# Zero-padded bias rows and last chunk, two buffers of turned probabilities, and the next normalisation batch by batch

**Profile.** The page is one execution under the profiler, slowest core; times in us unless marked ns, Lnnn a source line. Parts: engine busy times, 40 slices in busy tenths (PEclk is TensorE's granted clock), DMA queues, the critical chain, the costliest instruction groups (busy, mean ns, idle before and its releaser), DMA issues. The chain is left out here.

```text
span 946.9 us, 16710 instructions
## 1 busy us (share of the span) xinstructions
PE 880.7 (93%) x5373; PEld 514.4 (54%) x5373; DVE 766.2 (81%) x1813; ACT 600.0 (63%) x1410; POOL 672.3 (71%) x831
## 2 busy tenths in 40 slices
PE   6998999999999999999999998998996898879998
PEld 4654555555565555556555555653553444434555
DVE  6868898898899898998898997897889959873322
ACT  5788878767877877788666787474342455425221
POOL 3668889989999999999899888785564521365331
PEclk9999999999999999999999999997997999989999
DMA  9556556634443434453343445500681003500001
GB/s 325 183 121 148 123 106 135 126 63 85 79 74 73 85 70 72 84 80 75 70 74 68 84 79 150 147 23 12 138 153 39 1 0 90 89 23 1 23 22 44
DMA packets 223401, 81.33 MB, mean 86 GB/s; under 512 B 215716, under 2 KB 215896, under 8 KB 222424
## 3 DMA queue, kind: packets, MB, share of 16 engines
q1 hardware_dynamic: 223320, 80.33, 39.3%
HBM read 25.74 MB, written 2.12 MB: 29 GB/s over the span
## 5 line engine op out<-in xcount | busy, mean ns | idle before, releaser
L982 POOL TENSOR_TENSOR parts<-prob,parts 128x512 f16<-128x512 f32 (+3 forms) x256 | 247.2, 985 | 13.6 <-ACT parts L1168 3.6
L976 POOL TENSOR_SCALAR prob<-prob,sinv 128x512 f32<-128x512 f32 (+3 forms) x256 | 155.0, 605 | 64.8 <-DVE sinv L1513 44.5
L1177 ACT ACTIVATE prob<-prob,smin 128x512 f32<-128x512 f32 (+3 forms) x256 | 140.5, 550 | 49.7 <-DVE smin L1494 49.4
L1168 ACT ACTIVATE parts<-prob 128x512 f16<-128x512 f32 (+3 forms) x256 | 119.9, 468 | 60.6 <-POOL prob L976 49.4
L1494 DVE CUSTOM_DVE_ANT_0 prob<-bank,alibi 128x512 f32<-128x512 f32 (+3 forms) x256 | 111.0, 486 | 16.2 <-PE bank L99 10.8
L1899 PE MATMUL bank<-turned,v_hi 128*128 128x128 f16 (+3 forms) x512 | 103.6, 302 | 9.8 <-DMA turned<-parts 9.6
L99 PE MATMUL bank<-hT_hi,wqk_hi 128*128 128x512 f16 x256 | 97.6, 381 | 0.4 <-DVE hT_lo L538 0.2
L99 PE MATMUL bank<-hT_lo,wqk_hi 128*128 128x512 f16 x256 | 97.5, 381 | 0.0
L99 PE MATMUL bank<-hT_hi,wqk_lo 128*128 128x512 f16 x256 | 97.5, 381 | 0.0
L1409 DVE SCALAR_TENSOR_TENSOR q_lo<-bank,bcol,q_hi 128x512 f16<-128x512 f32 x64 | 47.9, 748 | 43.1 <-ACT q_hi L1130 42.7
L1450 DVE TENSOR_SCALAR onehot<-idx,entry,lutb 128x1072 f16<-128x1072 f16 x114 | 82.2, 763 | 0.0
(11 more groups left out here) (304 smaller groups left out, 2388.8 us busy)
## 6 DMA issues: line engine op xcount, KB each, us to landing
turned<-parts SPq DMA_TRANSPOSE x272, 2.9
stage<-in_wqk SPq DMA_DIRECT2D x8, 512.0 KB, 4.1
idx<-in_idx SPq DMA_DIRECT2D x1, 2144.0 KB, 14.4
stage<-in_wv SPq DMA_DIRECT2D x4, 512.0 KB, 6.2
stage<-in_wo SPq DMA_DIRECT2D x4, 512.0 KB, 3.9
gate<-gate_rows SPq DMA_DIRECT2D x4, 512.0 KB, 4.1
entpw<-in_entpw SPq DMA_DIRECT2D x2, 1024.0 KB, 5.4
entwT<-in_entwT SPq DMA_DIRECT2D x2, 1024.0 KB, 7.5
```

Source lines behind the costliest of these rows:

```text
L976: g.tensor_scalar(part, part, sinv[:, t:t + 1], PS, ALU.mult, ALU.mult).then_inc(s_norm, 1)
L982: g.tensor_tensor(prob_part(1, t), prob[:, SOFF[t]:SOFF[t] + (t + 1) * P], prob_part(0, t), ALU.subtract).then_inc(s_plo0, 1)
L1168: act.activation(prob_part(0, t), prob[:, SOFF[t]:SOFF[t] + (t + 1) * P], ACT.Copy).then_inc(s_phi0, 1)
L1177: act.activation(part, part, ACT.Exp, bias=smin[:, t:t + 1], scale=-1.0, accum_out=ssum[:, t:t + 1]).then_inc(s_exp, 1)
```

**Old kernel.**

- time, median of 3 runs: 947.84 us (942.97 to 948.49)
- profiled execution: 948.71 us, span 946.9 us
- TensorE (PE) busy: 880.7 us, 93% of the span
- VectorE (DVE) busy: 766.2 us, 81%
- GpSimd (POOL) busy: 672.3 us, 71%
- ScalarE (ACT) busy: 600.0 us, 63%
- mean granted TensorE clock: 0.978 of full speed

**Task.**

```python
h = layernorm(x) * (1 + ca) + sa;  x = x + ga * attention0(h)   # 16 heads of 128, ALiBi
h = layernorm(x) * (1 + cb) + sb;  x = x + gb * ffn0(h)         # sine * amp, then 2 x (ent, LN, path, LN)
h = layernorm(x) * (1 + ca) + sa;  x = x + ga * attention1(h)   # one head of 256
h = layernorm(x) * (1 + cb) + sb;  x = x + gb * ffn1(h)
# attention1: softmax(q @ k.T / 16) @ v, then out projection
# ffn1: weights lut[idx], inner width 688:  down(silu(gate(h)) * up(h))
```

**Patch.** The bias rows and `ones16` are widened from 2 to 128 rows; GpSimd clears `brow` first, so that the rows beyond the first two add nothing. `ffn1`'s last chunk of 48 is used with all 128 rows: GpSimd clears that chunk of `mT_hi` and `mT_lo`, and ScalarE waits for it before its first `silu`. For 9 of the 16 units (0 to 5, 13 to 15) the three small operations behind the statistics go from VectorE to GpSimd, as four operations there.

In the second attention there are two buffers of turned probabilities. TensorE turns the last tile of batch 0 (8 products with an fp16 identity), and ScalarE copies it out of PSUM. The layer norm ahead of `ffn1` is done for one batch at a time: statistics of batch 0 during batch 2, of batch 1 during batch 3; ScalarE and not VectorE scales `x`; TensorE turns batch 0 ahead of the last context and batch 1 behind it.

```diff
-    ones16 = new("ones16", [2, P], F16)
+    ones16 = new("ones16", [P, P], F16)
...
-    brow = b2("brow", [2, 4, D], F16)
+    brow = b2("brow", [P, 4, D], F16)
...
+    def by_gpsimd(u):
+        return u < WFIRST or u > WFIRST + WPIECES
...
-    turned1 = t3("turned1", [P, TB, 2 * TB, P], F16)
+    turned1 = [t3("turned1", [P, TB, 2 * TB, P], F16), layout(BIG)("turned1b", [P, TB, 2 * TB, P], F16)]
...
+            g.wait_ge(s_omm, NSTEP)
+            g.memset(brow[:], 0.0).then_inc(s_bzero, 1)
...
-                g.wait_ge(s_ve, u + 1)
+                if by_gpsimd(u):
+                    n = 2 * sum(by_gpsimd(w) for w in range(u))
+                    m2, dd = half_var[:, 2, tiles], half_var[:, 3, tiles]
+                    g.wait_ge(s_st, stats_done(u))
+                    g.tensor_tensor(dd, stats[:, tiles, 1], stats[:, tiles, 1], ALU.mult).then_inc(s_gst, 1)
+                    g.tensor_tensor(m2, stats[:, tiles, 2], stats[:, tiles, 5], ALU.add).then_inc(s_gst, 1)
+                    g.wait_ge(s_gst, n + 2)
+                    g.tensor_scalar(m2, m2, 1.0 / D, EPS * WS * WS, ALU.mult, ALU.add).then_inc(s_gm2, 1)
+                    g.wait_ge(s_gm2, n // 2 + 1)
+                    g.tensor_tensor(vareps[:, tiles], m2, dd, ALU.add).then_inc(s_gve, 1)
+                    g.wait_ge(s_gve, n // 2 + 1)
+                else:
+                    g.wait_ge(s_ve, sum(not by_gpsimd(w) for w in range(u + 1)))
                 g.tensor_tensor(rstd[:, tiles], vareps[:, tiles], mhalf[:, tiles], ALU.pow).then_inc(s_rs, 1)
...
             for i in range(B):
-                for t in range(TB):
+                for t in range(TB - 1 if i in BY_TENSOR else TB):
                     sp.wait_ge(s_tl1, TB * i + t + 1)
-                    if i and t == 0:
-                        sp.wait_ge(s_cm1, KT * i)
-                    sp.dma_start_transpose(turned1[:, t, :, :], parts1[:, t, :]).then_inc(s_tn1[t], 16)
+                    if i > 1 and t == 0:
+                        sp.wait_ge(s_cm1, KT * (i - 1))
+                    sp.dma_start_transpose(turned1[i % 2][:, t, :, :], parts1[:, t, :]).then_inc(s_tn1[t], 16)
...
+            def last_turned(i):
+                for part in range(2):
+                    act.wait_ge(s_pt1, part + 1)
+                    act.activation(turned1[0][:, TB - 1, part * TB:(part + 1) * TB, :].rearrange("p j q -> p (j q)"),
+                                   last_bank(part)[:, :], ACT.Copy).then_inc(s_pc1, 1)
+
+            def ln3_scale(b):
+                act.wait_ge(s_nmr3, b + 1)
+                for t in range(TB):
+                    i = b * TB + t
+                    act.activation(xq4[b][:, t, :], x[:, i, :], ACT.Identity, bias=mean[:, i:i + 1],
+                                   scale=rstd[:, i:i + 1]).then_inc(ln3.xn, 1)
...
                 if i == SPLIT:
                     prob_lo(i, 2)
+                    v.wait_ge(s_xa1, 5)
+                    ln3.free_slots(v)
+                    ln3.statistics(v, 0, mean, (0,))
...
                 if i == B - 1:
                     v.wait_ge(s_xa1, 2 * 5)
-                    ln3.free_slots(v)
-                    ln3.normalise(v, 0)
+                    ln3.statistics(v, 0, mean, (1,))
...
+                if i == 1:
+                    turn_last(0)
+                if i == B:
+                    pe.wait_ge(s_or1, 4)
+                    ln3.tensor(pe, 0, (0,))
                 if i:
                     context(i - 1)
                 if i == SPLIT:
                     score(i, TB - 1)
                 if i == B:
-                    ln3.tensor(pe, 0)
+                    ln3.tensor(pe, 0, (1,))
...
-        return w[0:(P if c < IC - 1 else LASTI), 2 * GW + c * D:2 * GW + (c + 1) * D]
+        return w[:, 2 * GW + c * D:2 * GW + (c + 1) * D]
...
+            for part in (mT_hi, mT_lo):
+                g.memset(part[:, LAST, :], 0.0).then_inc(s_mzero, 1)
             ln3.inverse(g, 1)
...
             act.preload_act_table(ACT.Silu)
+            act.wait_ge(s_mzero, 2)
...
-                            w = P if oc < IC - 1 else LASTI
                             tok = b * S + t * P
-                            pairs.append(((mT_hi[0:w, oc, ds(tok, P)], mT_lo[0:w, oc, ds(tok, P)]),
+                            pairs.append(((mT_hi[:, oc, ds(tok, P)], mT_lo[:, oc, ds(tok, P)]),
```

More of the change, by code:

```diff
@@ L640, in build @@
                                   s_nstat, s_nvar, s_nrstd, s_nxq, s_nturn, s_ntq, s_nhi, s_nlo, s_qmm, s_qhi,
-                                  s_qlo, s_kmm, s_khi, s_klo, s_vmm, s_vhi, s_vlo]
+                                  s_qlo, s_kmm, s_khi, s_klo, s_vmm, s_vhi, s_vlo, s_scored, s_masked, s_exp, s_inv, s_norm]
     b2a = layout(BIG)
@@ L713, in build @@
     s_hlo1, s_entw1 = k.sem("sine_lo1"), k.sem("ent1_first_in")
+    s_gst, s_gm2, s_gve = k.sem("stage_parts"), k.sem("stage_m2"), k.sem("stage_vareps_gpsimd")
+    s_bzero, s_mzero = k.sem("bias_rows_zero"), k.sem("m_last_zero")
     s_brow = [k.sem(f"bias_row_joined{i}") for i in range(4)]
@@ L727, in stage_of, with stats_done @@
         return u // B, u % B
+    def by_gpsimd(u):
+        return u < WFIRST or u > WFIRST + WPIECES
+    def stats_done(u):
+        return TB * (u + 1) + 2 * sum(not by_gpsimd(w) for w in range(u))
     def stage_bank(b, t):
@@ L793, in decode_late @@
             v.tensor_tensor(w[:, columns], w[:, columns], onehot[:, part, :], ALU.add).then_inc(s_dec, 1)
+    ident16 = t3c("ident16", [P, P], F16)
     assert t3c.pos[0] <= DEC, t3c.pos[0] - DEC
@@ L1242, in bias_hi @@
             def bias_hi(*two):
+                act.wait_ge(s_bzero, 1)
                 for i in two:
@@ L1659, in statistics @@
                 tiles = slice(b * TB, (b + 1) * TB)
-                done = (TB + 2) * u
+                done = TB * u + 2 * sum(not by_gpsimd(w) for w in range(u))
                 for t in range(TB):
@@ L1663, in statistics @@
                     v.bn_stats(stats[:, b * TB + t, :], stage_bank(b, t)).then_inc(s_st, 1)
+                if by_gpsimd(u):
+                    return
                 v.wait_ge(s_st, done + TB)
@@ L2032, in build, with last_bank @@
     s_tn1 = [k.sem(f"prob1_turned{t}") for t in range(TB)]
+    s_id16, s_pt1, s_pc1, s_nmr3 = (k.sem(n) for n in ("ident16", "prob1_last_psum", "prob1_last_copied",
+                                                        "ln3_offset"))
+    BY_TENSOR = (0,)
+    def last_bank(part):
+        return bank[4 + part]
     SCALE1 = 1.0 / (WS * WS * D ** 0.5)
@@ L2038, in build, with turned1_part @@
     SPLIT = 2
-    def turned1_part(part, j):
-        whole = turned1[:, 0, part * TB + j, :]
+    def turned1_part(i, part, j):
+        whole = turned1[i % 2][:, 0, part * TB + j, :]
         return bass.AP(tensor=whole.tensor, offset=whole.offset, ap=[whole.ap[0], [2 * TB * P, TB], [1, P]])
@@ L2058, in _, with ln3_inverse @@
             g.wait_ge(s_gb1, B)
+            def ln3_inverse(b):
+                ln3.inverse(g, 0, (b,))
+                g.wait_ge(ln3.rstd, b + 1)
+                part = slice(b * TB, (b + 1) * TB)
+                g.tensor_tensor(mean[:, part], mean[:, part], rstd[:, part], ALU.mult).then_inc(s_nmr3, 1)
             for i in range(B):
@@ L2062, in _ @@
                     g.tensor_tensor(xt, xt, gbo[:, i, :], ALU.add).then_inc(s_xa1, 1)
+                if i == 1:
+                    ln3_inverse(0)
                 if i < B - 1:
@@ L2070, in _ @@
                     pack_last(g)
-                    ln3.inverse(g, 0)
+                    ln3_inverse(1)
             ln3.split_lo(g, 0)
@@ L2076, in _ @@
             act.preload_act_table(ACT.Exp)
+            act.activation(ident16[:], ident[:], ACT.Copy).then_inc(s_id16, 1)
+            def last_turned(i):
[9 more added lines that the diff above has]
+                                   scale=rstd[:, i:i + 1]).then_inc(ln3.xn, 1)
             def exp_of(i, t):
@@ L2086, in prob_hi @@
                 act.wait_ge(s_iv1, 2 * (TB * i + t) + 2)
-                if i:
+                if i and t < TB - 1:
                     act.wait_ge(s_tn1[t], 16 * i)
+                elif i == 1:
+                    act.wait_ge(s_pt1, 2)
+                elif i:
+                    act.wait_ge(s_tn1[t], 16 * (i - 1))
                 act.activation(parts1[:, t, 0:S], prob1[:, t, :], ACT.Copy, scale=sinv1[:, t:t + 1]
@@ L2097, in _ @@
             for i in range(B + 1):
+                if i == 1:
+                    last_turned(0)
+                if i == B:
+                    ln3.scalar(act, 0, (0,))
                 if i < B:
@@ L2116, in _ @@
                     prob_hi(i, 3)
-            ln3.scalar(act, 0)
+                    ln3_scale(0)
+                if i == B - 1:
+                    ln3_scale(1)
+            ln3.scalar(act, 0, (1,))
         @block.vector
@@ L2185, in _ @@
                     v.wait_ge(s_xa1, 2 * 5)
-                    ln3.free_slots(v)
-                    ln3.normalise(v, 0)
```

(27 more changed lines are left out.)

**Forecast.** The prediction took TensorE to set the pace in the four stages. Stages 6.5 us, last chunk 2.5 us and second attention 4 us sum to 13 us, from 947.84 us to about 935 us, range 927 to 943 us.

**Outcome.** Faster: a run takes 1.0% less time than it did.

The change takes 936.39 us (median of 7 runs, 933.27 to 940.42) against 947.84 us: a ratio of 0.9895, 95% interval 0.9864 to 0.9925. Repeated beside some of its parts it measured 0.9879 (0.9837 to 0.9922). Some executions, of the kernel before above all, had a granted clock of 0.95 or less and took 2 to 5% longer; ratios, and the medians of the experiments, leave them out.

The account below looks back on a forecast made before the run.

Parts of the forecast that it names:

- The bias product loses 0.1 us at each edge, and 128 rows end that: Stages, two-row bias product: start distances fall from 0.21 to 0.11 us, 0.2 us for each of 64 tiles, 12.8 us.
- Of those 12.8 us, 6.5 us get through: Four stages: with VectorE and the DMA engines nearly as tight as TensorE, 6.5 us of the bias product's saving remain.
- The moved operations relieve VectorE by half a microsecond in 9 units: Stages: three small operations moved to GpSimd take about half a microsecond off VectorE in 9 units, within the 6.5 us.
- The last chunk gives 2.5 us: 48-row chunk of ffn1: 16 tiles at 0.2 us are 3.2 us; clearing gives back 0.7 us, 2.5 us stay.
- The loss at the chunk's exit: 48-row chunk of ffn1: the loss seen at its entry was assumed at its exit too, within the 3.2 us.
- The attention gives 4 us: Second attention: TensorE's two waits of 7.0 us for turned probabilities shrink; 4 us counted, VectorE's softmax still setting the rhythm.
- The first of its two waits: Second attention: turning on TensorE shortens its first 7.0 us wait for turned probabilities, within the 4 us.
- The second, 4.1 us: Second attention: the next normalisation fills TensorE's second wait for turned probabilities, taken as 7.0 us, within the 4 us.
- The way to a slower end, a microsecond for each small operation on GpSimd: Stages: GpSimd's chain holds up the first six units about 3 us each, 18 us, giving 953 us; over 1% slower: 0.05.

**Why the prediction was right, and which of its steps was not.**

The forecast was 935 us, 927 to 943 us; measured were 936.39 us. The main cause of the measured outcome is the reworked second attention: put in alone it took 0.9946 of the time before (0.9922 to 0.9971), 5.1 us, and together with the deep last chunk 0.991 (0.9875 to 0.9944), most of the 0.9879 to 0.9895 of the whole change. The wide bias rows, to which (with three small operations moved to GpSimd) the forecast gave half of its 13 us, brought nothing that could be measured alone: 1.0002 (0.9967 to 1.0038).

- **The bias product loses 0.1 us at each edge, and 128 rows end that: held.** The distances fell from 0.21 to 0.11 us at both edges. The Trainium skill, TensorEngine Tiling (Array Packing), section Key Properties, says a change of tiling mode drains TensorE. These rows fit that, though none shows in which mode a product ran.
- **Of those 12.8 us, 6.5 us get through: this is the step that failed.** VectorE (3.4 us for a unit of four tiles) and the DMA engines (3.2 us) were called nearly as tight as TensorE's 3.1 us, though both figures are above it, and the 6.5 us were not worked out from them. The DMA engines' figure was too low as well: it came from the last stretch of the stages, 696 to 712 us, where they were busy for 0.82. In 680 to 696 us they were busy for 0.94 before the change, which is 3.7 us of a 3.9 us unit, an estimate with loads of weights in it. Traces in which the clock stayed up early in the stages show 68.6 to 69.1 us from the first stage product to the last bias product with two-row products and 65.0 to 66.3 us with wide ones. TensorE then waited 8.0 us for turned parts, 1.5 us before, and the DMA engines were busy throughout 680 to 696 us. Without the transposes of the low parts the same stretch took 59.5 us. Of the 2 to 4 us left, part went again behind the stages, where VectorE is busy over 15 of 16 us whatever TensorE does: up to the next attention's first exp, the sum is 124.3 to 125.9 us with the whole change and 126.2 to 127.9 us with two-row products, so 0.3 to 3.6 us in place of 6.5 us.
- **The moved operations relieve VectorE by half a microsecond in 9 units: true of VectorE, and of no use that could be measured.** With wide rows and moved operations the kernel took 0.9989 (0.9959 to 1.0018). On GpSimd they are a row of 1.0 us ahead of the power, and a unit there took 3.35 us, while TensorE needs 3.06 us.
- **The last chunk gives 2.5 us: not shown by the time.** Alone it measured 1.0006 (0.9986 to 1.0025). The loss at the chunk's exit, which the forecast had only supposed, is there (0.21 us, as at its entry) and is gone with 128 rows. From the end of the attention on, its trace is 0.4 us shorter than that of the kernel before and 2.1 us shorter than one with wide rows and the old chunk; beside the new attention the chunk gave 2.3 us.
- **The attention gives 4 us: the size held, with a little more, but not by the way foretold.** TensorE's wait for turned probabilities went from 7.0 to 1.2 us. The first of its two waits was shortened by the turn on TensorE, as foretold, from 2.9 to 1.2 us. The second, 4.1 us, was to be filled by the next normalisation, but that is only 0.9 us of TensorE's work there (823.29 to 824.16 us). By the trace it ended because the second buffer, which the forecast did not count on, let the last batch's transposes be issued at 816.31 us and not at 822.12 us; with one buffer they waited for TensorE's products of the batch before. No kernel had the second buffer alone. The stretch from the first exp to the last out product went from 63.8 or 65.2 us to 57.2 to 58.7 us. Some 3 to 4 us of that were given back at once: the attention's end passed from VectorE (844.36 us, GpSimd 843.28 us) to GpSimd (838.03 us, VectorE 835.91 us), and TensorE waited 5.6 us, not 2.8 us, to begin the feed-forward. With GpSimd's additions moved ahead that wait was 3.4 us, yet the feed-forward behind it took 98.4 us and not 96.7 us in the trace. What the shorter wait is worth in time stays open (0.9859, 0.9806 to 0.9912).
- **The way to a slower end, a microsecond for each small operation on GpSimd: did not come.** They took 0.2 us each, and 1.0 us for all four with the waits between them.

So the sum was met in part by luck: the attention and the chunk, 6.5 us in the forecast, carry some 8 us of the measured gain, and the stages less than they were given. Whether the stages part adds a microsecond or three to the others is not settled: 0.991 without it and 0.9879 with it, on the same chip, have intervals that overlap.

**What to carry to other kernels.**

A lone product with few rows among 128-row products cost more in its edges than in itself here (0.2 us against 0.11 us); filling its rows with zeros is cheap, but ask first which engine is the second slowest, because a stage whose DMA transposes and VectorE are at 80 to 95% passes on little of what TensorE saves. A wait for a transfer may be a wait for the buffer that the transfer writes: look at what the queue waited for before filling the gap with other work. When an attention is shortened, look at which engine ends it afterwards: work placed on a slow engine's queue behind a wait can become the new last piece. And before a gain is put down to the largest term of a diff, run each term alone.

**What the hardware showed that was not expected.**

A VectorE operation on four columns took over eight times its usual time beside a clearing on GpSimd. After (GpSimd and VectorE, one timeline each):

```profile
840.08 1.80 POOL L2378 MEMSET mT_lo<- 128x2048 f16 x1
```

```profile
840.46 1.44 DVE L357 TENSOR_SCALAR mean<-half_var 128x4 f32<-128x4 f32 x1
840.54 1.37 DVE L358 SCALAR_TENSOR_TENSOR half_var<-half_var 128x4 f32<-128x4 f32 x1
```

Both end with the clearing, at 841.9 us; with the attention alone, where nothing is cleared, the first took 0.17 us:

```profile
838.30 0.17 DVE L357 TENSOR_SCALAR mean<-half_var 128x4 f32<-128x4 f32 x1
```

All six traces with the clearing show 1.4 us. The Trainium skill, SBUF — State Buffer, section Who interferes with whom, says that a VectorE operation in a two-port mode, which `tensor_scalar` can be, and GpSimd lock each other out for a whole instruction. The rows agree, with 1.3 us lost here, if the operation ran in such a mode, which no row shows.

Early in the stages, where TensorE runs a row of small fp32 products, the granted clock in some traces fell to the lower level for a time. In the two where it fell furthest, TensorE had just waited 1.7 and 2.5 us; in two others it had waited 1.8 and 2.4 us, and the clock stayed up. Two traces in the same stretch, of the wide rows with the moved operations, and of the attention alone:

```profile
648.00:664.00 16.00, 13.90 (x64) 6.81 (x65) 10.03 (x22) 5.26 (x14) 6.35 (x14) 0.68 0.09 17
```

```profile
648.00:664.00 16.00, 15.84 (x104) 8.13 (x101) 13.25 (x36) 7.79 (x21) 7.38 (x8) 1.00 0.18 34
```

It fell to 0.68, part of the stretch at the lower level (1.2 and not 2.4 GHz), in 2 of 10 traces; four of the small products took 0.59 to 0.63 us each before and 0.38 us after. This came once with two-row and once with wide products, and the stages were then about 5 to 8 us longer (74.0 against 69.1 us, 72.6 against 65.0 to 66.3 us). Six others show shorter dips, 0.79 to 0.96 in stretches of 8 us between 640 and 656 us. The two traces of the first comparison differ in this too, so most of the 7.7 us between their stages is the clock (4.9 us, by the 69.1 us of other two-row traces).
